# Reordered sums between the last projections, a scaled C, and an FFN quantization in two halves

## The diff under test

The products of the states are multiplied by a C that already carries `rs1` (on GpSimd for the first half, on VectorE for the second), so the scaling `y` goes and the skip term gets one more multiplication by `rs1`. On TensorE the first two of the eight `reduce` steps of the first half move ahead of the projections of the second, the second of them split around `project_out`; the transposes of the FFN weight (`fw`) move behind the projections; a fifth `reduce` stands ahead of `dtx_cols`. The quantization works on two halves of 64 columns by turns, waiting with `sync_but(n)` for all but the last n marked steps; ScalarE's square now starts after its first step, and the fourth waits for it. `keep_warm` issues matmuls whose results nobody reads, two behind the projection of y and three behind `mean`.

```diff
-    bc_ps = [(bank[0] if p == LAST else misc)[:, 0:n] for p, (_, n) in enumerate(PARTS)]
+    bc_ps = [(bank[6] if p == LAST else misc)[:, 0:n] for p, (_, n) in enumerate(PARTS)]
...
-    fw_ps, c_ps, out_ps, var_ps, fT_ps = bank[1], bank[4], bank[5], bank[6], bank[1]
+    fw_ps, c_ps, out_ps, var_ps, fT_ps = bank[4], bank[4], bank[5], bank[6], bank[1]
...
+        def sync_but(n):
+            eng.wait_ge(s, count[0] - n)
...
+                    pool.wait_ge(s_z[p], 1)
+                    pool.tensor_tensor(bc[p][STATE:P, :], bc[p][STATE:P, :], rs[p][STATE:P, 1, :], ALU.mult).then_inc(s_bc, 1)
+                    pool.wait_ge(s_bc, 1)
+                    link(pool.tensor_tensor(wsq0[:], rs1, rs1, ALU.mult))
+                    link(pool.tensor_tensor(rms0[:], ve[:, 1, 0:n], wsq0[:], ALU.mult))
                     mark(pool.tensor_tensor(xw0[:], xw0[:], spread(wsq0[:], p), ALU.mult))
                     link(pool.tensor_tensor(rms0[:], rms0[:], rs0, ALU.mult))
                     pool.tensor_tensor(xD[p][:], xD[p][:], spread(rms0[:], p), ALU.mult).then_inc(s_xD[p], 1)
...
-                    act.wait_ge(s_bc, NP)
...
-            tail(LAST, "fw", 0)
             tail(LAST, "square", 0)
             tail(LAST, "rc_rep", 0)
             tail(LAST, "b_high", 0)
             tail(LAST, "rsqrt", 0)
             tail(LAST, "scale", 0)
             tail(LAST, "softplus", 0)
+            tail(LAST, "fw", 0)
             tail(LAST, "seed_decay", 0)
             tail(LAST, "dtx_low", 0)
             for i in range(6):
...
-                        dve.tensor_copy(bc[p][STATE:P, :], bc_ps[p][STATE:P, :]).then_inc(s_bc, 1)
+                        dve.tensor_copy(bc[p][STATE:P, :], bc_ps[p][STATE:P, :])
...
-                    if p == LAST:
-                        dve.wait_ge(s_bcp, p + 1)
-                        dve.tensor_copy(bc[p][STATE:P, :], bc_ps[p][STATE:P, :]).then_inc(s_bc, 1)
...
                     mark(dve.tensor_tensor(z_ps[p], z_ps[p], spread(rs1, p), ALU.mult))
                     dve.wait_ge(s_xwA, 4)
                     link(dve.tensor_tensor(xw1, xw1, spread(rs1, p), ALU.mult))
+                    dve.wait_ge(s_bcp, p + 1)
+                    dve.tensor_tensor(bc[p][STATE:P, :], bc_ps[p][STATE:P, :], rs[p][STATE:P, 1, :], ALU.mult).then_inc(s_bc, 1)
                     mark(dve.tensor_tensor(z_ps[p], z_ps[p], dtb_c[:].unsqueeze(2).broadcast_to([P, 2, n]), ALU.add))
                     link(dve.tensor_tensor(xw1, xw1, spread(rs1, p), ALU.mult))
                 if name == "skip":
 
                     link(dve.tensor_tensor(xD1, xD1, spread(ve[:, 1, 0:n], p), ALU.mult))
+                    link(dve.tensor_tensor(xD1, xD1, spread(rs1, p), ALU.mult))
                     link(dve.tensor_tensor(xD1, xD1, spread(rs1, p), ALU.mult))
                     dve.tensor_tensor(xD[p][:], xD1, spread(rs0, p), ALU.mult).then_inc(s_xD[p], 1)
...
-                    mark(dve.tensor_reduce(ysum[p][:, i, :], red_ps[p][i].rearrange("p (k q) -> p q k", q=n), AX.X, ALU.add))
+                    dve.tensor_reduce(yT[:, i, tok], red_ps[p][i].rearrange("p (k q) -> p q k", q=n), AX.X, ALU.add).then_inc(s_y, 1)
...
+                if name == "ffn_quant":
+
+                    def q(k, half):
+                        c, b = slice(HW // 2 * half, HW // 2 * (half + 1)), slice(2 * half, 2 * half + 2)
+                        return quantize_op(dve, k, c_ps[:, c], fq[0][:, c], fq[1][:, c], fq[2][:, c], fq[3][:, c],
+                                           fscale[:, b], finv[:, b], fq[4][:, c], fnew[:])
+
+                    def both(k):
+
+                        for half in range(2):
+                            sync_but(1)
+                            mark(q(k, half))
+                    dve.wait_ge(s_yp, 1)
+                    mark(q(0, 0))
+                    q(0, 1).then_inc(s_fv, 1)
                     sync()
-                    dve.tensor_tensor(yT[:, :, tok], ysum[p][:], spread(rs1, p), ALU.mult).then_inc(s_y, 1)
-                if name == "ffn_quant":
-
-                    def q(k):
-                        return quantize_op(dve, k, c_ps[:, 0:HW], fq[0], fq[1], fq[2], fq[3], fscale[:], finv[:], fq[4], fnew[:])
-                    dve.wait_ge(s_yp, 1)
-                    link(q(0))
-                    link(q(1))
-                    link(q(2))
-                    q(3).then_inc(s_fv, 1)
+                    mark(q(1, 0))
                     dve.wait_ge(s_fv, 1)
+                    mark(q(1, 1))
+                    both(2)
+                    dve.wait_ge(s_fss, 1)
+                    both(3)
                     dve.wait_ge(s_cleared, 1)
-                    link(q(4))
-                    mark(q(5))
-                    mark(q(6))
+                    both(4)
+                    sync_but(1)
+                    mark(q(5, 0))
+                    mark(q(6, 0))
+                    sync_but(2)
+                    mark(q(5, 1))
+                    mark(q(6, 1))
                     dve.wait_ge(s_fvar, 1)
                     dve.tensor_scalar(fve[:], var_ps[:, 0:1], LN_EPS, None, ALU.add).then_inc(s_fve, 1)
-                    sync()
-                    mark(q(7))
-                    mark(q(8))
-                    sync()
-                    mark(q(9))
+                    for k in (7, 9):
+                        for half in range(2):
+                            sync_but(2)
+                            mark(q(k, half))
+                            mark(q(k + 1, half))
                     dve.wait_ge(s_frsq, 1)
                     mark(dve.scalar_tensor_tensor(fnew[:], fguess[:], -0.5, fve[:], ALU.mult, ALU.mult))
-                    link(q(10))
+                    sync_but(3)
+                    mark(q(11, 0))
+                    sync_but(1)
                     mark(dve.tensor_tensor(fnew[:], fnew[:], fguess[:], ALU.mult))
-                    link(q(11))
+                    mark(q(11, 1))
+                    sync_but(1)
                     link(dve.scalar_tensor_tensor(fnew[:], fnew[:], 1.5, fguess[:], ALU.add, ALU.mult))
-                    q(12).then_inc(s_fq, 1)
+                    for half in range(2):
+                        q(12, half).then_inc(s_fq, 1)
...
-            tail(0, "y", 0)
             for i in range(2):
                 tail(LAST, "bank", i)
-            tail(LAST, "y", 0)
...
+            def keep_warm(count):
+
+                for _ in range(count):
+                    pe.matmul(misc[:, 0:DM], ident[:], wdT[:, 0, :], start=True, stop=True)
...
                     if p == LAST:
-                        pe.wait_ge(s_ptL, NG * TILES)
+                        pe.wait_ge(s_scan[0], NCH[0] - 1)
...
                 if name == "fw":
                     pe.wait_ge(s_fwq, QUANT_OPS)
-                    pe.wait_ge(s_ptL, NG * TILES)
+                    pe.wait_ge(s_last_oT, 1)
...
+                        if i == 3:
+                            pe.wait_ge(s_wdT, 1)
...
-                if name == "reduce":
+                if name == "reduce_high":
+
+                    h, g, s = chunk(p, i)
+                    pe.matmul(red_ps[p][h], ident[:], dA[p][:, h, s.start + 256 // n:s.stop], start=False, stop=False)
+                if name in ("reduce", "reduce_low"):
 
                     h, g, s = chunk(p, i)
                     per = 256 // n
                     half = [k for k in range(NCH[p]) if chunk(p, k)[0] == h]
                     if p < LAST and i == 0:
-                        pe.wait_ge(s_wdT, 1)
+                        pe.wait_ge(s_ptL, NG * TILES)
                     if p == LAST and i == half[0]:
                         pe.wait_ge(s_dtx[p], 1)
                         pe.wait_ge(s_dxL, NP)
                     pe.wait_ge(*gate_done(p, i))
-                    for s0 in range(s.start, s.stop, per):
+                    for s0 in range(s.start, s.stop if name == "reduce" else s.start + per, per):
                         last = pe.matmul(red_ps[p][h], ident[:], dA[p][:, h, s0:s0 + per], start=i == half[0] and s0 == s.start,
                                          stop=i == half[-1] and s0 + per == s.stop)
...
                         pe.matmul(out_ps[0:NQ, HW * h:HW * h + HW], rc[:, h, :], ident[:], start=h == 0, stop=False)
                     for h in range(2):
                         pe.matmul(out_ps[0:NQ, 0:DM], yT[:, h, :], opT[:, h, :], start=False, stop=False)
+                    keep_warm(2)
...
             project_v(last - 1)
             pv_group(last, 3)
             project_out(last - 1)
+            tail(0, "reduce", 0)
+            transpose_o(last)
             tail(0, "u", 5)
-            transpose_o(last)
             tail(0, "u", 6)
-            tail(LAST, "fw", 0)
             project_v(last)
             tail(0, "u", 7)
+            tail(0, "reduce_low", 1)
             project_out(last)
+            tail(0, "reduce_high", 1)
             tail(LAST, "project", 0)
-            for i in range(4):
```

(39 more changed lines are left out.)

## What the kernel has to compute

```python
x = x + xattn(layernorm(x), ctx, Wq, Wk, Wv, Wo, bo)

# selective scan on xn = rmsnorm(layernorm(x)) * norm_w
delta_lo, B, C = split(xn @ x_proj_w.T, [16, 16 + 64])
delta = softplus(delta_lo @ dt_proj_w.T + dt_proj_b)
A = -exp(A_log)
for each token:
    h = exp(delta[:, None] * A) * h + delta[:, None] * B[None, :] * xn[:, None]
    y = sum(h * C[None, :], axis=-1)
x = x + (y + xn * D) @ out_proj_w.T

# linear layer, blocks of 32
scale = max(max(abs(block)) / 7.5, 1e-30)
q = nearest_on_fp6_grid(block / scale)        # for inputs and for weights
x = x + (xq * xs) @ (wq * ws).T + bias
```

## Where the time went without the edit

| what | value |
|---|---|
| median of 3 runs (lowest, highest) | 163.78 us (161.41, 164.13) |
| the profiled execution: time, span of its slowest core | 162.5 us, 160.9 us |
| busy share of the span: TensorE, VectorE, ScalarE, GpSimd | 89%, 59%, 47%, 39% |
| granted TensorE clock in 40 slices (9 is full, 5 is half) | `9985599999999999999999999999985589999965` |
| TensorE busy in the same slices, in tenths | `5855999899999999999999999799998999987642` |
| chain that ended last | PE 62%, issue 8%, ACT 7%, DVE 6%, POOL 5%, DMA 4% |

### One profiled run, no edit

The page is one execution under the profiler, slowest core; times in us unless marked ns, Lnnn a source line. Parts: engine busy times, 40 slices in busy tenths (PEclk is TensorE's granted clock), DMA queues, the critical chain, the costliest instruction groups (busy, mean ns, idle before and its releaser), DMA issues.

```text
span 160.9 us, 3491 instructions; the slowest of 8 cores (158.3 to 160.9 us)
## 1 busy us (share of the span) xinstructions
PE 143.7 (89%) x969; PEld 128.3 (80%) x969; DVE 94.5 (59%) x214; ACT 76.2 (47%) x217; POOL 62.4 (39%) x87
## 2 busy tenths in 40 slices
PE   5855999899999999999999999799998999987642
PEld 5745898798898999999989998698878888876520
DVE  1264744758638528649456538459765616996541
ACT  3133058875655754444643458296123529920110
POOL 5047034680400300000022569986663999900000
PEclk9985599999999999999999999999985589999965
DMA  3999999900000000000000800000000350000000
GB/s 83 228 276 310 294 334 231 177 20 0 4 0 0 6 0 0 4 4 0 0 4 6 256 1 4 0 2 2 4 0 0 89 176 4 0 0 0 4 4 16
DMA packets 6289, 10.23 MB, mean 64 GB/s; under 512 B 925, under 2 KB 3902, under 8 KB 6142
## 3 DMA queue, kind: packets, MB, share of 16 engines
q1 hardware_dynamic: 6270, 10.00, 22.8%
HBM read 9.92 MB, written 0.08 MB: 62 GB/s over the span
## 4 chain that ended last, share of the span: by engine, by line
PE 62%; issue 8%; ACT 7%; DVE 6%; POOL 5%; DMA 4%; SPq 3%; POOLq 0%; DVEq 0%; ACTq 0%
PE bank L1305 11%; PE bank L1286 7%; PE bank L1307 5%; DMA decay<-wq 4%; PE bank L1265 4%; PE bank L1356 3%; PE bank L1271 3%; PE bank L1274 3%; PE bank L1268 3%; PE bank L1275 3%; POOL decay L415 3%; ACT decay L750 3%; PE bank L1451 2%; PE bank L1339 2%; PE bank L1342 2%
## 5 line engine op out<-in xcount | busy, mean ns | idle before, releaser
L1305 PE MATMUL bank<-rows,ptH 128*128 128x386 f32 (+1 forms) x104 | 34.0, 378 | 0.7 <-DVE qpL L945 0.7
L959 DVE TENSOR_REDUCE cmax<-bank 128x1 f32<-128x384 f32 (+2 forms) x32 | 18.1, 566 | 14.7 <-PE bank L1275 14.6
L721 ACT ACTIVATE ptH<-bank 128x384 fp32r<-128x384 f32 (+1 forms) x32 | 16.4, 518 | 21.2 <-PE bank L1286 21.1
L1307 PE MATMUL bank<-rows,ptL 128*128 128x194 f32 (+1 forms) x104 | 26.2, 252 | 0.0
L970 DVE TENSOR_TENSOR ptL<-bank,ptH 128x384 fp32r<-128x384 f32 (+1 forms) x32 | 18.7, 586 | 11.7 <-ACT ptH L721 11.6
L1305 PEld LDWEIGHTS bank<-rows,ptH 128*128 128x128 f32 (+1 forms) x104 | 19.6, 189 | 1.1 <-issue 0.9
L1076 DVE TENSOR_TENSOR_SCAN state<-decay,bank 128x512 f32<-128x512 f32 x16 | 18.6, 1205 | 2.5 <-PE bank L1436 1.4
L1307 PEld LDWEIGHTS bank<-rows,ptL 128*128 128x128 f32 (+1 forms) x104 | 19.9, 191 | 0.0
L1451 PE MATMUL bank<-decay,ident 128*128 128x256 f32 x64 | 18.5, 433 | 0.5 <-DVE decay L1081 0.5
L713 ACT ACTIVATE prob<-bank,nmax 128x384 f32<-128x384 f32 (+2 forms) x32 | 17.3, 593 | 0.7 <-DVE nmax L963 0.6
L1286 PE MATMUL bank<-ident,prob 128*128 128x128 f32 (+1 forms) x104 | 16.6, 275 | 0.0
(11 more groups left out here) (245 smaller groups left out, 279.0 us busy)
## 6 DMA issues: line engine op xcount, KB each, us to landing
decay<-wq SPq DMA_DIRECT2D x4, 256.0 KB, 7.2
decay<-wk SPq DMA_DIRECT2D x4, 256.0 KB, 7.5
wo_s<-wo SPq DMA_DIRECT2D x1, 1024.0 KB, 9.4
bcr<-bc_scratch SPq DMA_DIRECT2D x2, 512.0 KB, 4.8
ct<-bc_scratch SPq DMA_DIRECT2D x2, 512.0 KB, 5.2
state<-ctxT SPq DMA_DIRECT2D x4, 192.0 KB, 6.2
bcr<-ctx SPq DMA_DIRECT2D x2, 288.0 KB, 9.3
state<-ctxT SPq DMA_DIRECT2D x2, 256.0 KB, 5.3
```

Of the source, the lines that this page charges most:

```text
L721: act.activation(ptH[i % PT_BUFS][:, 0:n, :], pt_of(t, g)[:, 0:n * P].rearrange("p (n q) -> p n q", n=n), ACT.Copy).then_inc(s_ptH, 1)
L959: ins = dve.tensor_reduce(cmax[:, t % 2, c:c + 1], bank[c][:, 0:n], AX.X, ALU.max)
L1305: pe.matmul(o_of(t)[:, 0:RW], ptH[i % PT_BUFS][0:m, k, :], rows[0:m, k0 + k, :], start=k0 + k == 0, stop=False)
L1307: last = pe.matmul(o_of(t)[:, 0:RH], ptL[i % PT_BUFS][0:m, k, :], rows[0:m, k0 + k, 0:RH], start=False, stop=k0 + k == KT - 1)
```

## On the chip

The kernel now needs 1.1% more time.

Over 20 runs of each, the changed kernel takes 163.88 us in the median (162.53 to 165.00) and the kernel before 162.03 us (161.06 to 164.13). The ratio is 1.0106, 95% interval 1.0077 to 1.0135. It is the ratio of the means, 163.73 and 162.01 us, without the slow runs, two of the changed kernel and four of the kernel before. The three runs shown ahead of the prediction, with their median of 163.78 us, lay high. In its profiled execution the changed kernel took 163.72 us; core 4 was the slowest.

A forecast was written before the change was run, and what follows sets the result against it. TensorE's order was taken as the bound, with transposes of dt*x waiting behind half-clock sums. Terms -1.4 + 0.3 - 0.35 - 0.3 - 0.7 gave -2.45, about -2.9 with both clock gains: 160.9 us, range 158.6 to 163.4.

The forecast's parts named there:

- both gains of the clock coming together: Whole kernel: somewhat more gain where both clock gains meet, moving the sum from -2.45 to about -2.9 us.
- What bound the kernel: Second half's set-up: transposes of dt*x stand on TensorE behind first-half sums at half clock, losing 3.1 us.
- Whether the clock holds at 120 to 130 us: TensorE before the transposes: filled idle places keep it fast, given 60%; if the clock still falls, 0.3 us gain.
- What that brings to the scans: Second-half scans: GpSimd's eight 1.0 us steps become the limit; ScalarE's last decays come 2.0 to 2.4 us earlier.
- Everything behind the transposes at full clock: Second half: at 2.4 GHz the transposes follow dt*x at once and projections end earlier; weighted clock gain 1.4 us.
- strongest way to a slower kernel: Both old clock falls remain, moved sums delay the last output projection 0.4 us, unread matmuls hold up mean square: 165 us.
- The price of the moved sums: First half: the deferred scan and the longer skip chain cost 0.3 us.
- dropping the scaling of y: Tail: the scaling of y, 0.23 us and its wait, goes, gaining 0.35 us.
- the quantization in halves: Tail: halves hide each other's latency in the 5.12 us quantization, gaining 0.3 us.
- at the last projection: Tail: with unread matmuls it takes about 1.0 us instead of 1.94, at 70%, gaining 0.7 us.

## Afterwards

### Why the prediction was wrong

**The main cause.** The change keeps TensorE fast at 120 to 130 us and so sets it idle in short places from 127 us on. There the granted clock falls to half (1.2 GHz) and stays there for 10.2 us on six cores and 13.7 us on two. This time the sums of the states, which end the scan layer, lie in the slow stretch: the last sum ends 5.99 us behind the last gate (median of the cores) instead of 2.26. That is 3.7 us lost, more than the 1.6 us won at the scans and the 1.6 us won in the tail together. With six unread matmuls put into the idle places, and nothing else changed but one wait that they need, the clock stayed full there on 7 of 8 cores, the last sum came 2.26 us behind the last gate, and the kernel took 160.78 us (median), 1.4% less than the kernel before (ratio of the means 0.9863, interval 0.9813 to 0.9914). So the change as such was worth more than it cost; the half clock turned it round.

**The sum.** Forecast were -2.9 us from 163.78 us, the median of three runs; the median of 20 runs of that kernel is 162.03 us, so the same forecast from there would have been 159.1 us. The terms add up to -2.45; the other 0.45, for both gains of the clock coming together, has no row behind it, and gains weighted by their chances already hold that case. Measured are 163.88 us, and the ratio gives 0.0106 x 162.03 = +1.7. By the medians of the cores the stages give +0.53 - 1.62 + 3.73 - 1.59 = +1.05; the time is that of the slowest core, and on the two cores with 13.7 us at half clock the last sum ends 7.2 to 7.4 us behind the last gate. That the time stayed within 2%, to which 0.57 was given, came of gains and a larger loss that largely cancel, which is not how the sum came to it.

**What bound the kernel: right.** The prediction said that the transposes of dt*x stand on TensorE for 3.1 us behind sums at half clock. In the kernel before it was 1.6 to 3.2 us by core, 3.0 in the median; in the changed kernel they start 0.15 us after their input is ready, on every core.

**Whether the clock holds at 120 to 130 us: right, on a reason read too strongly.** It was given 60%, since TensorE had been idle for 0.4 to 0.6 us several times just ahead of the fall. In the 8 us ahead of the fall there are two such places on seven cores, 0.39 and 0.58 us, and on core 1, from which the prediction's rows came, only the one of 0.39 us. In the changed kernel one idle place of over 0.15 us is left between 113 and 127 us on core 4, of 0.26 us, and the clock was 1.00 from 120 to 130 us on all 8 cores. It was so too with the order alone on the kernel before, so this belongs to the order.

**What that brings to the scans: mechanism right, size read from an extreme core.** It was given as 2.0 to 2.4 us at the end of the scans. On core 1, from which the rows came, it is 22.22 - 19.79 = 2.4 us, from the last residual sum of the attention to the last scan. But core 1 had been at half clock for 10.2 us before, and the median core for 6.8; by the medians it is 21.41 - 19.79 = 1.6 us. GpSimd and then ScalarE became the limit, as forecast, and ScalarE waits 0.73 us for GpSimd on core 4. GpSimd's steps are not eight of 1.0 us, as the prediction counted, but seven of 1.0 and three short ones, 7.9 us in all. Beside that, and not foreseen, the sixth and the eighth scan wait on all 8 cores for TensorE at half clock, whose last input comes 0.1 to 0.3 us behind ScalarE's last decay. With the six unread matmuls the last scan follows ScalarE, and the stretch takes 19.60 us, 1.8 us less than in the kernel before.

**Everything behind the transposes at full clock: this is the step that failed.** The sum took the sums of the states after the last gate as they were, 2.26 us, and the only falls of the clock that it looked at were the two of the kernel before. It never asked what a TensorE that is done early does next. On every core it waits 0.61 us for dt*x and 0.80 us for VectorE's second copy before the clock falls, and 0.3 to 0.6 us for the seed around the fall or after it. It is busy 4.29 of 6 us between 127 and 133 us on core 4, where in the kernel before it had a backlog and was busy all 6. The loss is the +3.7 us that the sum lacked. The prediction's strongest way to a slower kernel, given as 165 us, missed it too: it had the clock falling in the same two places as before, and not in a third. That 165 lies near the measured 163.88 is luck: the clock held in both old places. With the order of TensorE undone and the rest kept, the kernel took 161.46 us (0.9905), and with the order alone on the kernel before 165.89 us (1.0168).

The Trainium skill, in "TensorE: Matmul & The Clock Gate", section "A second HAM failure mode: psum-queue depth-cycling", tells of a kernel in which TensorE idles briefly and often between groups of matmuls and its clock goes back and forth between two levels. This case's trace agrees in that the clock falls without a long idle place: none ahead of the fall on core 4 is longer than 0.80 us. It falls once there, and does not go back and forth.

**The price of the moved sums: left out of the sum.** The sum had 0.3 us for a scan of the first half that comes later and for the longer skip chain. The 0.4 us by which the moved sums would delay the last output projection stood only in the way to a slower kernel. The attention's last residual sum did come 0.53 us later (15.85 against 15.32 us from the start of the last exps), with the order alone on the kernel before as well. The skip chain cost next to nothing: on core 4 it ends at 128.69 us, and VectorE's second copy, whose input is ready at 128.56, starts at 128.72. The cost of the later scan was not measured by itself.

**The tail: right within 0.1 us.** Forecast were 0.35 us for dropping the scaling of y, 0.3 for the quantization in halves and, if the clock held, about 1.0 at the last projection (0.7 at a chance of 70%). From the last total of the states to the projection of y it is 0.15 us instead of 0.48, so 0.33. The quantization takes 4.91 us instead of 5.11, so 0.20. From its end to the end of the last projection it is 2.02 us instead of 3.05, so 1.03. Those are 1.56 us of the 1.59 by which the stretch shrank.

**The unread matmuls: less than they looked.** Without them the changed kernel took 164.51 us (ratio 1.0096, interval 1.0046 to 1.0146), which can't be told from 1.0106. From the last total of the states to the last add they win 0.4 us in the median. They lengthen the quantization by 0.18 us (4.91 against 4.73), as the mean square stands behind them on TensorE; so the halves by themselves won 0.38 us and not 0.20. From the end of the quantization to the end of the projection they win 0.58 us in the median: 1.04 on two cores, where without them the clock fell 1.8 us before the projection, and 0.2 to 0.6 on the other six, where it fell within it. In the kernel before the clock fell ahead of the projection on every core and the projection took 1.94 us; in the old order, with the unread matmuls and the rest of the change kept, it took 1.05 us on every core.

### What to carry to other kernels

When a change takes a backlog off TensorE, list where it will now be idle, and which work on the path comes after that: a fall of the clock costs what runs in the slow stretch, and a stretch moved onto the last sums cost 3.7 us where the old one cost the scans 1.6. Time an order change together with a few unread matmuls in its new idle places before it is judged, since here they decided between 1.1% slower and 1.4% faster. Read stage times as medians of all cores: the slowest core of one execution can be an extreme in just the quantity that the sum rests on.

### What the runs showed of the hardware that was not expected

After its fall the clock did not come back when TensorE became busy. On core 4 of the changed kernel TensorE was busy 12.69 of the 13 us from 133 to 146 us, and the granted clock was 0.50 throughout. In the kernel before, half clock between 119 and 150 us lasted 3.4 to 10.2 us by core; in the changed kernel 10.2 or 13.7 us.

Busy time at half clock deceives. From 134 to 146 us TensorE shows as fully busy on core 4 of the changed kernel, and it has 37 matmul records from 133 to 146 us, where the kernel with six unread matmuls more has 70 while showing less busy time, 12.32 against 12.69 us. Only the clock column and the counts tell the two apart.

Whether the clock falls is not certain even with the idle places filled: on core 6 of the kernel with six unread matmuls more it fell for 3.4 us at 134 us, with TensorE busy 3.57 of the 4 us before it. On core 4, where it held, TensorE was busy 3.57 us between 130 and 134 us too. So the busy time does not settle it by itself: in the kernel before, the clock of core 1 fell at 119.86 us with TensorE busy 5.56 of the 6 us before it. What does settle it stays open. Which of the six matmuls are needed was not tried.
